# One gathered round in sixty is fetched row by row from the queues of SyncE and ScalarE

## What was changed

Two bodies of the loop form a pair, and the last two bodies stand alone, so there are 10 pairs of 60 rounds. In the last round of a pair GpSimd issues no gather. The 128 rows of that round come by 128 DMAs of one row each, 64 issued by SyncE and 64 by ScalarE, spread over the pair's four halves: 16 from each engine per half, in two parts of 8. For each part the engine loads 8 node numbers from SBUF into registers and then issues 8 DMAs with these numbers as row addresses. They land in `lone_rows`, and VectorE waits for both counts of 64 before it reads it. Ahead of the loop VectorE copies the 10 index columns, TensorE transposes them, ScalarE turns them into integers, and SyncE lays them out on one partition.

```diff
+        def fetch_rows(engine, which, b, q, part):
+            first = q * (P // 2) + part * ROW_LOAD
+            _, nodes = nc.values_load_multi_w_load_instructions(
+                row_list[0:1, bass.ds(b * P + first, ROW_LOAD)], engines=[which], min_val=0, max_val=NODES + P - 1, ...)
+            for k, node in enumerate(nodes):
+                engine.dma_start(lone_rows[first + k:first + k + 1, :], h_dram[bass.ds(node, 1), :]).then_inc(s_lone[q], 16)
...
 # SyncE
-            with sp.Fori(0, BODIES) as i:
+            with sp.Fori(0, PAIRS) as b:
+                for u in range(2):
+                    for h in range(2):
+                        for part in range(ROW_PARTS):
+                            fetch_rows(sp, mybir.EngineType.SP, b, 0, ROW_PARTS * (2 * u + h) + part)
+                        store_rounds(2 * b + u, h)   # waits, load_x_again and the four stores, as before
...
 # GpSimd
+            with pool.Fori(0, PAIRS) as b:
+                for u in range(2):
+                    for h in range(2):
+                        gather_half(2 * b + u, h, HR - u * h)   # HR rounds, HR - 1 in the pair's last half
...
 # ScalarE
+            act.wait_ge(s_row_list, 16)
+            with act.Fori(0, PAIRS) as b:
+                for u in range(2):
+                    for h in range(2):
+                        base_tile(AHEAD + 4 * b + 2 * u + h, h)
+                        for part in range(ROW_PARTS):
+                            fetch_rows(act, mybir.EngineType.Activation, b, 1, ROW_PARTS * (2 * u + h) + part)
+                        stage_next(2 * b + u, h)   # waits for the half's last round, copies nbr_now and same_now
...
 # VectorE, in the last round of a pair
+                        if alone:
+                            for q in range(2):
+                                dve.wait_ge(s_lone[q], 16 * (P // 2) * b + 16 * (P // 2))
...
-                                                 scalar=same_now[:, h, r:r + 1], in1=ring[:, slot, :],
+                                                 scalar=same_now[:, h, r:r + 1],
+                                                 in1=lone_rows if alone else ring[:, slot, :],
```

More of the change, by code:

```diff
@@ L60 @@
 ROUNDS = 2 * HR * BODIES
+PAIRS = BODIES // 2 - 1
+ROW_LOAD = 8
+ROW_PARTS = P // 2 // 4 // ROW_LOAD
 GROUPS_OF_ROUNDS = [range(0, 4), range(4, 8), range(8, 12), range(12, HR)]
@@ L135, in build @@
         runmax = sb("runmax", [P, 2 * HR, D], F32)
-        srt = sb("srt", [P, ROUNDS + 1], F32)
-        seg = sb("seg", [P, ROUNDS + 1], I32)
+        srt_seg = sb("srt_seg", [P, 2 * ROUNDS + 2], F32)
+        srt = srt_seg[:, 0:ROUNDS + 1]
+        seg = srt_seg[:, ROUNDS + 1:].bitcast(I32)
+        row_list = srt_seg[0:1, 0:PAIRS * P].bitcast(I32)
+        row_cols = sb("row_cols", [P, PAIRS], F32)
+        row_turned = bias[0:PAIRS, 0:P].bitcast(I32)
         nbr = sb("nbr", [P, ROUNDS], I32)
@@ L150, in build @@
         e_nbr = e_sorted[:, 2 * E_ROUNDS:3 * E_ROUNDS].bitcast(I32)
-        e_same = sb("e_same", [P, E_ROUNDS], F32)
-        e_node_f = sb("e_node_f", [P, E_ROUNDS], F32)
-        e_node_t = sb("e_node_t", [P, E_ROUNDS], F32)
+        e_math = sb("e_math", [P, 3 * E_ROUNDS], F32)
+        e_same = e_math[:, 0:E_ROUNDS]
+        e_node_f = e_math[:, E_ROUNDS:2 * E_ROUNDS]
+        e_node_t = e_math[:, 2 * E_ROUNDS:3 * E_ROUNDS]
+        lone_rows = e_math[:, 0:D]
         e_minus_p = sb("e_minus_p", [P, E_ROUNDS], F32)
@@ L208, in build @@
         carry_ps = xt_ps[:, 0, 0:D]
+        row_ps = bp[0:PAIRS, BANK + P:BANK + 2 * P]
         e_fwd_ps = tp[:, 0:P]
@@ L277, in build @@
         s_staged = sem("halves_staged")
+        s_row_cols = sem("row_columns_copied")
+        s_row_turned = sem("row_columns_transposed")
+        s_row_ints = sem("row_columns_as_integers")
+        s_row_list = sem("row_list_stored")
+        s_lone = [sem(f"rows_fetched_one_by_one_{q}") for q in range(2)]
         s_same = sem("first_marks_staged")
@@ L377, in build @@
         DECODED = 19 + LATE
+        def fetch_rows(engine, which, b, q, part):
+            first = q * (P // 2) + part * ROW_LOAD
+            _, nodes = nc.values_load_multi_w_load_instructions(
+                row_list[0:1, bass.ds(b * P + first, ROW_LOAD)], engines=[which], min_val=0, max_val=NODES + P - 1,
+                skip_runtime_bounds_check_because="the sort's keys hold destination nodes in these bits")
+            for k, node in enumerate(nodes):
+                engine.dma_start(lone_rows[first + k:first + k + 1, :], h_dram[bass.ds(node, 1), :]).then_inc(s_lone[q], 16)
         block = ctx.enter_context(nc.Block())
@@ L445, in _, with store_rounds @@
                 load_x_again(n, n % 2)
-            with sp.Fori(0, BODIES) as i:
-                for h in range(2):
[L450 to L457, removed]
+            def store_rounds(i, h):
+                sp.wait_ge(s_b_turned, AHEAD + 2 * i + h - 1)
+                load_x_again(AHEAD + 2 * i + h, h)
+                for rounds in GROUPS_OF_ROUNDS:
+                    a, e = rounds.start, rounds.stop
+                    stored = s_tab[h] if e < HR else s_tab_end[h]
+                    sp.wait_ge(s_acc, 1 + 2 * HR * i + HR * h + e)
+                    sp.dma_start(table_rounds[:, bass.ds(2 * HR * i + HR * h + a, e - a), :],
+                                 runmax[:, h * HR + a:h * HR + e, :]).then_inc(stored, 16)
+            sp.wait_ge(s_dec, DECODED)
+            sp.wait_ge(s_row_ints, 1)
+            sp.dma_start(row_list.rearrange("a (b p) -> a b p", p=P), row_turned).then_inc(s_row_list, 16)
+            sp.wait_ge(s_row_list, 16)
+            with sp.Fori(0, PAIRS) as b:
[4 more added lines that the diff above has]
+                        store_rounds(2 * b + u, h)
+            for i in (BODIES - 2, BODIES - 1):
+                for h in range(2):
+                    store_rounds(i, h)
             sp.wait_ge(s_fix, FIX_DONE)
@@ L533, in _, with gather_half @@
             pool.wait_ge(s_e_ext, 16)
[L534 to L540, removed]
+            def gather_half(i, h, n):
+                pool.wait_ge(s_staged, 2 * i + h + 1)
+                pool.sem_inc(s_pool, 1)
+                for g, rounds in enumerate(GROUPS_OF_ROUNDS):
+                    for r in rounds:
+                        if r < n:
                             pool.indirect_dma_start(
@@ L543, in _ @@
                                 bass.IndirectOffsetOnAxis(ap=nbr_now[:, h, r:r + 1], axis=0)).then_inc(s_rows[h][g], 16)
+            with pool.Fori(0, PAIRS) as b:
+                for u in range(2):
+                    for h in range(2):
+                        gather_half(2 * b + u, h, HR - u * h)
+            for i in (BODIES - 2, BODIES - 1):
+                for h in range(2):
+                    gather_half(i, h, HR)
             early_result(range(NT - E_AGG_AT_END, NT - E_AGG_AT_END // 2))
@@ L693, in _ @@
                 product_base(n, n % 2)
+            pe.wait_ge(s_row_cols, 1)
+            pe.transpose(row_ps, row_cols[:, :], ident).then_inc(s_row_turned, 1)
             pe.wait_ge(s_consts, 32)
+            pe.wait_ge(s_row_ints, 1)
             pe.wait_ge(s_fix, 1)
@@ L856, in _, with stage_next @@
                 stage_same(h, h * HR).then_inc(s_same, 1)
[L857 to L863, removed]
+            act.wait_ge(s_row_turned, 1)
+            act.copy(row_turned, row_ps).then_inc(s_row_ints, 1)
+            def stage_next(i, h):
+                act.wait_ge(s_acc, 1 + 2 * HR * i + (h + 1) * HR)
+                stage_neighbours(h, 2 * HR * (i + 1) + h * HR)
+                stage_same(h, 2 * HR * (i + 1) + h * HR).then_inc(s_staged, 1)
+            act.wait_ge(s_row_list, 16)
+            with act.Fori(0, PAIRS) as b:
+                for u in range(2):
+                    for h in range(2):
+                        base_tile(AHEAD + 4 * b + 2 * u + h, h)
+                        for part in range(ROW_PARTS):
+                            fetch_rows(act, mybir.EngineType.Activation, b, 1, ROW_PARTS * (2 * u + h) + part)
+                        stage_next(2 * b + u, h)
+            for h in range(2):
+                base_tile(AHEAD + 2 * (BODIES - 2) + h, h)
+                stage_next(BODIES - 2, h)
             for h in range(2):
@@ L1218, in _ @@
             link(dve.tensor_scalar(nbr[:, 2 * HR:], bits[:, 2 * HR + 1:], (1 << DST_BITS) - 1, None, ALU.bitwise_and))
+            dve.tensor_copy(row_cols[:, :], nbr[:, 0:PAIRS * 4 * HR].rearrange("p (b r) -> p b r", r=4 * HR)[:, :, 4 * HR - 1]).then_inc(s_row_cols, 1)
             link(dve.tensor_tensor(same[:, :], seg[:, 1:], seg[:, 0:ROUNDS], ALU.is_equal))
@@ L1297, in one_hots, with half_of_rounds @@
                                   ALU.is_equal).then_inc(s_hot, 1)
-            def half_of_rounds(i, h, last=False):
+            def half_of_rounds(i, h, b, u, last=False):
                 t0 = 2 * HR * i + HR * h
@@ L1312, in half_of_rounds @@
                                 one_hots(i, 1)
```

(25 more changed lines are left out.)

## What the kernel has to compute

```python
neighbors = input_matrix[edge_trg]
neighbors_repr = relu(neighbors @ fc_w + fc_b)
aggregated = segment_max(neighbors_repr, edge_src, num_segments=n_nodes)
aggregated = maximum(aggregated, 0.0)
concat = concatenate([input_matrix, aggregated], axis=1)
return layernorm(x + concat @ weights_matrix)
```

## Baseline

| what | value |
|---|---|
| median of 3 runs | 1268.23 us (1268.1 to 1269.03) |
| profiled execution, its span | 1269.51 us, 1267.6 us |
| GpSimd (POOL) busy | 882.0 us (70%) |
| VectorE (DVE) busy | 798.3 us (63%) |
| ScalarE (ACT) busy | 241.0 us (19%) |
| TensorE (PE) busy | 326.8 us (26%) |
| queue of GpSimd's gathers | 42592 packets, 116.32 MB, 32.1% of the 16 DMA engines' span |
| queue of SyncE's transfers | 43076 packets, 130.96 MB, 28.6% |

### Its profile

The page is one execution under the profiler, slowest core; times in us unless marked ns, Lnnn a source line. Parts: engine busy times, 40 slices in busy tenths (PEclk is TensorE's granted clock), DMA queues, the critical chain, the costliest instruction groups (busy, mean ns, idle before and its releaser), DMA issues. The chain is left out here.

```text
span 1267.6 us, 10637 instructions
## 1 busy us (share of the span) xinstructions
PE 326.8 (26%) x1844; PEld 223.9 (18%) x1844; DVE 798.3 (63%) x1975; ACT 241.0 (19%) x729; POOL 882.0 (70%) x902
## 2 busy tenths in 40 slices
PE   5861111113112112112112112112112112112396
PEld 4751111102101011011011011011011011011374
DVE  7997998997145555555555555555555555556497
ACT  3537787101000000000000000000000000000166
POOL 0017777748777777777777777777777777777773
PEclk9985555555655555555555555555555555555699
DMA  8525555543366666666666666666666666666455
GB/s 208 176 92 180 183 187 187 193 133 113 110 201 219 221 204 218 218 201 218 221 203 221 217 210 218 213 207 217 216 209 216 216 207 221 212 208 218 145 181 183
DMA packets 86007, 247.94 MB, mean 196 GB/s; under 512 B 19319, under 2 KB 27489, under 8 KB 85982
## 3 DMA queue, kind: packets, MB, share of 16 engines
q0 software_dynamic: 42592, 116.32, 32.1%
q1 hardware_dynamic: 43076, 130.96, 28.6%
q10 hardware_dynamic: 314, 0.40, 0.1%
HBM read 131.19 MB, written 116.41 MB: 195 GB/s over the span
## 5 line engine op out<-in xcount | busy, mean ns | idle before, releaser
L541 POOL DMA_INDIRECT ring<-h_rows,nbr_now x660 | 635.0, 962 | 201.0 <-issue 195.5
L1318 DVE SCALAR_TENSOR_TENSOR runmax<-runmax,same_now,ring 128x256 f32<-128x256 f32 x660 | 321.5, 487 | 394.9 <-DMA ring<-h_rows,nbr_now 377.5
L706 PE MATMUL tp<-hot_i,hot_p 128*128 128x50 bf16 x660 | 35.5, 218 | 594.2 <-DVE hot_i L1295 594.2
L517 POOL DMA_INDIRECT ring<-h_rows,e_sorted x125 | 132.3, 1058 | 41.3 <-issue 35.6
L706 PEld LDWEIGHTS tp<-hot_i,hot_p 128*128 128x128 bf16 x660 | 29.5, 119 | 624.9 <-DVE hot_i L1295 624.9
L918 DVE TENSOR_TENSOR base<-base 128x192 f32<-128x192 f32 (+6 forms) x353 | 117.7, 334 | 5.1
L919 DVE TENSOR_TENSOR base<-base 128x192 f32<-128x192 f32 (+6 forms) x353 | 116.3, 329 | 0.0
L592 ACT COPY xt<-xt_ps 128x250 f32<-128x250 f32 x150 | 55.2, 368 | 319.7 <-PE xt_ps L566 273.7
L683 PE MATMUL mm_ps<-w_cat,xt 128*125 128x256 f32 x200 | 100.9, 656 | 23.1 <-ACT xt L592 23.1
L1293 DVE TENSOR_TENSOR hot_p<-bp,node_p 128x1920 bf16<-128x1920 f32 x44 | 94.7, 2153 | 6.6 <-issue 5.9
L836 ACT COPY nbr_now<-nbr 128x15 int32 (+1 forms) x44 | 8.9, 204 | 450.9 <-DVE runmax L1318 439.5
(11 more groups left out here) (169 smaller groups left out, 513.0 us busy)
## 6 DMA issues: line engine op xcount, KB each, us to landing
running_max<-runmax SPq DMA_DIRECT2D x132, 512.0 KB
running_max<-runmax SPq DMA_DIRECT2D x44, 384.0 KB, 3.2
early_running_max<-runmax SPq DMA_DIRECT2D x24, 640.0 KB, 3.4
ring<-h_rows,nbr_now POOLq DMA_INDIRECT x660, 3.1
x_again<-in_x SPq DMA_DIRECT2D x50, 125.0 KB
agg<-in_x SPq DMA_DIRECT2D x10, 560.0 KB
out_y<-base SPq DMA_DIRECT2D x10, 560.0 KB
h_rows<-runmax SPq DMA_DIRECT2D x9, 560.0 KB
```

Source lines behind the costliest of these rows:

```text
L517: pool.indirect_dma_start(ring[:, r % E_SLOTS, :], None, h_dram[0:NODES, :], bass.IndirectOffsetOnAxis(ap=e_nbr[:, r:r + 1], axis=0)).then ...
L541: pool.indirect_dma_start(ring[:, h * HR + r, :], None, h_dram, bass.IndirectOffsetOnAxis(ap=nbr_now[:, h, r:r + 1], axis=0)).then_inc(s_r ...
L706: ins = pe.matmul(cnt_ps, hot_p[:, h, r, :], hot_i[:, h, r, :], start=False, stop=False, skip_group_check=True)
L1318: dve.scalar_tensor_tensor(out=runmax[:, slot, :], in0=runmax[:, slot - 1 if slot else 2 * HR - 1, :], scalar=same_now[:, h, r:r + 1], in1 ...
```

## Forecast, written ahead of the run

The prediction took GpSimd's issue of gathers to set the main loop's pace. Ten gathers fewer at 1.27 us gave 12.7 us less, with the row fetches hidden in slack and nothing else changed: 1256 us, range 1254 to 1272 us.

## Measured

Change in run time: +0.98%.

The changed kernel takes 1280.71 us (median of 4 runs, 1277.61 to 1284.89) against 1268.58 us before (1268.1 to 1269.03). The ratio is 1.0098, 95% interval 1.0067 to 1.0128: slower by about 1%. The profiled execution took 1277.61 us, the shortest of the four; its span is 1275.7 us.

What follows compares the result with a forecast made beforehand.

Steps and rivals of the forecast that it cites:

- The gain: Main loop, GpSimd: ten gathers fewer at 1.27 us each, all on the path that sets the end, 12.7 us less.
- The price of a row: SyncE and ScalarE: 0.4 to 0.5 us per row with address and register load share, 6.4 to 8 us per 16.
- The sum: Each half: SyncE's rows, tile, ScalarE's rows, about 7 + 8.7 + 7 = 23 us, within 19 us plus 15 us.
- 15 us of slack: Between staging of a half's indices at 457.3 us and GpSimd's need at about 472.6 us: some 15 us of delay hidden.
- wait in the pair's last round: VectorE may wait some us for ScalarE's rows in a pair's last round; the slack was said to cover it.
- The rival named: Row over about 0.6 us: chains and last-round wait exceed slack, GpSimd stalls 4 us per pair, about 1295 us; slower 0.26.
- The order within SyncE's half: SyncE's rows delay the load of x_again; tile ready 8.7 us after that load, then ScalarE's rows and staging.

## Afterwards

### Why the prediction was wrong

The forecast was 1256 us, and the kernel takes 1280.71 us, 1% slower than before. The main cause is a chain of issues that starts late and ends too late: a pair's last round waits for its rows, 8.1 us on average, and in the first half after it SyncE's 16 row fetches stand ahead of its load of `x_again`, the tile waits for that load, ScalarE's 16 row fetches wait for the tile, and the staging (ScalarE's copy of the next indices for GpSimd) waits for them. GpSimd stalls about 2.2 us longer than its usual gap in nine of the ten pairs, 19.9 us in all. With only the load of `x_again` put ahead of SyncE's rows, and every row still fetched, the stalls vanish and the kernel takes 1257.73 us.

- **The gain was nearly right.** It was said that ten gathers of 1.27 us lie on the path that sets the end, 12.7 us. A kernel without any row fetch takes 1257.48 us, 0.9905 of the time before (0.9884 to 0.9926): 12 us less by this ratio, 10.7 us by the medians. The stretch from its first gather to its last is 9.6 us shorter than before, since each gather left took 5 ns more in that trace.
- **The price of a row was too low.** It was put at 0.4 to 0.5 us with its share of the register load, 6.4 to 8 us for 16 rows. Behind the first pair, 16 rows with their two register loads took 9.7 us on SyncE and 8.7 us on ScalarE, or 0.61 and 0.54 us per row. The issues alone take 0.41 us per row (8 rows in 3.26 us on ScalarE); behind that pair the two register loads took 1.30 and 0.69 us on SyncE and 1.07 and 0.78 us on ScalarE. In the following half SyncE's first register load, issued right behind four stores, took 2.25 us.
- **The sum left out where the chain starts; this is the step that failed.** The two fetches and the tile were added to 23 us and held against 34 us (19 us of a half and 15 us of slack); some us of wait in the pair's last round were called covered by the same slack and not added. That wait measured 8.1 us on average, the chain 26.1 to 27.1 us, and the one follows the other, because the chain of the next half starts at the pair's delayed end. Behind the first pair they make 9.1 and 26.4 us, 35.5 us in all, while GpSimd ran out of gathers after 32.6 us: the pair's last round leaves it one gather less. Over the nine pairs the two sums are 33.4 to 35.5 us and 32.4 to 33.6 us, and the next gather starts 0.8 us after the staging ends. By these sums each error alone would have stayed hidden: 23 us with a wait of 8.1 us are 31.1 us, and a chain of 25.6 to 27.6 us without the wait, in the kernel that leaves out the rows of the pair's last half alone, gave 1258.38 us and no stall.
- **The rival named was this mechanism, with its size off.** A slower end was foreseen if a row cost over 0.6 us, with stalls of 4 us in each pair and 1295 us. The rows cost 0.54 and 0.61 us, the stall was 2.2 us in nine pairs, and the time 1280.71 us. The estimate of 0.4 to 0.5 us stood so near that bound that a chance of 0.66 for faster and an upper end of 1272 us were too sure.
- **The order within SyncE's half was seen and not priced as the weak point.** The prediction said that SyncE's rows delay the load of `x_again`; it didn't ask what the two fetches would cost side by side, with the load ahead of SyncE's rows (1257.73 us). Either engine's rows alone cost nothing measurable: 1254.44 us with SyncE's, 1256.71 us with ScalarE's.
- **The account of the profiled run.** The stretch from the first gather to the last grew by 10.7 us, from 834.6 to 845.3 us. Ten gathers less are worth 12.6 us of it (834.6 us / 660 x 10), the stalls cost 19.9 us, and the mean gather was 5 ns slower, 3.3 us over 650: 10.6 us more. The 5 ns are not the rows' doing, since the kernel without rows shows the same mean of 967 ns. The work outside the stretch took 2.6 us less, so this execution was 8.1 us longer than the profiled one before (1277.61 against 1269.51 us); the medians are 12.1 us apart.

What stays open: it wasn't measured why the mean gather differs by some ns from one profiled kernel to the next, nor the 2.6 us outside the stretch. The changed kernel's runs spread over 7.3 us, those of the kernel before beside them over 0.9 us. In the trace the stall varies from pair to pair, 0.86 to 3.42 us beyond the usual gap, so a few tenths on the chain move the total; what moves it from run to run wasn't measured.

### What to carry to other kernels

Work moved to an idle engine is not free because the engine is idle: ask what that engine issues next, and who waits for it. Put the load that starts a chain ahead of bulk issues with a late use, and add up the whole chain from the latest point at which it can begin, the late end of the stage before it included. When an estimate lies within a tenth or two of its own breaking point, the chances should say so.

### What the runs showed of the hardware

- A one-row DMA of 1 KB takes the issuing engine nearly as long as one of 125 KB: 0.228 us (median on SyncE) against 0.26 us for a load of `x_again`. With two register operations of 0.037 and 0.029 us and the gaps between them, one row follows the other every 0.41 us on SyncE.
- A register load from SBUF takes longer for more values: the shortest of 8 node numbers took 0.68 us on SyncE and 0.72 us on ScalarE, the shortest of 16 took 1.20 and 1.18 us. The Trainium skill, page "DMA: Bandwidth & Descriptors", section "Latency and other measured facts", states a `tensor_load` floor of about 600 ns; the trace agrees with a shortest load of 684 ns, for 8 values.
- Beside stores that were just issued the load takes longer. In the changed kernel SyncE's first load of 8 in a half, behind the stores, took 0.69 to 2.53 us, 1.30 in the median; the second one, behind eight row fetches, took 0.68 to 0.77 us. Where the four stores had been issued within some 3.5 us it took 1.6 to 2.5 us; where they were spread over 4.9 us or more, 0.7 to 1.6 us. SyncE's median of 2.06 us for 16 values has this delay in it, so it isn't the price of the values alone.
